# Last mixture layer: dense over all experts, or only the kept pairs in tiles of 128 slots

### Which function is being tuned?

```python
# x: 2048 tokens of 128; E = 8 experts of hidden width F = 512; CAPACITY = 2
logits = xf @ gate_weight.T
scores = softmax(logits, axis=-1).T
k = S * CAPACITY                                   # 4096 of the 16384 (expert, token) pairs
vals, idx = top_k(scores.reshape(-1), k)
eidx, tidx = idx // S, idx % S
gate = zeros((E, S)).at[eidx, tidx].add(vals)      # 0 for a pair that is not kept
h = gelu(einsum('sd,edf->esf', xf, W1) + b1[:, None, :])
y = einsum('esf,efd->esd', h, W2) + b2[:, None, :]
out = einsum('es,esd->sd', gate, y) + gelu(xf @ Ws1 + bs1) @ Ws2 + bs2
x = layernorm(x + out)
```

### What was edited?

The 4,096 kept pairs are listed by expert, each expert's list rounded up to whole tiles of 128 slots, which takes at most 39 tiles. For each tile GpSimd fetches the 128 token rows from a copy in HBM, TensorE turns them, multiplies with the tile's expert (its number is read from SBUF into a register of TensorE and of ScalarE), turns the hidden layer, multiplies down, ScalarE scales by the gates, and GpSimd scatters the 128 rows with an adding DMA into one of two sums in HBM, tiles in turn. At the end both sums are loaded, added, turned back and added to `xT`. The lists are made on the chip by comparisons and matmuls, three tiles at a time.

```diff
+CH_TILES = CHOSEN // P + CH_EXPERTS - 1        # 39
+LIST_TILES = 3
+FETCH_AHEAD = 4
+GOT_RING = 8
+HID_RING = 3
+RESULT_RING = 4
...
+        @block.sync
+            for n in range(2):
+                sp.wait_ge(scattered[n], 16 * ((CH_TILES + 1 - n) // 2))
+            for i in range(B):
+                for n in range(2):
+                    sp.dma_start(y[:, n, i * CT:(i + 1) * CT, :],
+                                 sums_dram[n][0:T, :].rearrange("(p t) c -> p t c", t=TT)
+                                 [:, i * CT:(i + 1) * CT, :]).then_inc(sums_loaded[i], 16)
...
+            def fetch(g):
+                pool.wait_ge(places_listed, g // LIST_TILES + 1)
+                wait(pool, tile_turned, g - GOT_RING + 1)
+                nc.gpsimd.indirect_dma_start(
+                    out=got[:, g % GOT_RING, :], out_offset=None, in_=rows_dram,
+                    in_offset=bass.IndirectOffsetOnAxis(ap=fetch_at[:, g:g + 1], axis=0)) \
+                    .then_inc(fetched[g % GOT_RING], 16)
+            def scatter(g):
+                pool.wait_ge(result_ready, g + 1)
+                wait(pool, scattered[g % 2], 16 * (g // 2))
+                nc.gpsimd.indirect_dma_start(
+                    out=sums_dram[g % 2], out_offset=bass.IndirectOffsetOnAxis(ap=put_at[:, g:g + 1], axis=0),
+                    in_=results[:, g % RESULT_RING, :], in_offset=None, compute_op=ALU.add) \
+                    .then_inc(scattered[g % 2], 16)
...
+            for g in range(FETCH_AHEAD):
+                fetch(g)
+            for g in range(CH_TILES):
+                if g + FETCH_AHEAD < CH_TILES:
+                    fetch(g + FETCH_AHEAD)
+                scatter(g)
...
-            def up(n):
-                i, e = divmod(n, E)
-                for m in range(CH_HT):
-                    wait_up_bank(pe, up_use(n, m))
-                    nc.tensor.matmul(up_ps[up_use(n, m) % UP_BANKS][:, :], w1[:, e, m * P:(m + 1) * P],
-                                     xT[:, cols(i)], start=True, stop=True).then_inc(up_ready, 1)
...
+            def make_list(k):
+                wait(pe, chosen_ready, k + 1)
+                wait(pe, gates_listed, k)
+                for j in range(LIST_TILES):
+                    mine = chosen[:, k % 2, j * P:(j + 1) * P]
+                    nc.tensor.matmul(list_ps[:, j, :], mine, ranks[:, :], start=True, stop=True)
+                    last = nc.tensor.matmul(gates_ps[:, j, :], mine, gatesT[:, :], start=True, stop=True)
+                last.then_inc(list_ps_ready, 1)
+            def expert_of(g):
+                return nc.tensor.value_load(expert[0:1, g:g + 1], min_val=0, max_val=E - 1)
+            def turn(g):
+                pe.wait_ge(fetched[g % GOT_RING], 16 * (g // GOT_RING + 1))
+                wait(pe, tile_kept, g)
+                nc.tensor.transpose(tile_ps, got[:, g % GOT_RING, :], core.ident[:, :]).then_inc(tile_turned, 1)
+            def up(g):
+                pe.wait_ge(places_listed, g // LIST_TILES + 1)
+                e = expert_of(g)
+                pe.wait_ge(tile_kept, g + 1)
+                wait(pe, up_kept, g - 1)
+                nc.tensor.matmul(up_ps[g % 2][:, :], tileT[:, g % 2, :],
+                                 w1[:, bass.ds(e, 1), :], start=True, stop=True).then_inc(up_ready, 1)
+            def turn_hidden(g):
+                pe.wait_ge(up_kept, g + 1)
+                wait(pe, gelu_ready, HT * (g - 1))
+                for m in range(HT):
+                    last = nc.tensor.transpose(hid_ps[g % 2][:, m * P:(m + 1) * P],
+                                               up_sb[:, g % 2, m * P:(m + 1) * P], core.ident[:, :])
+                last.then_inc(hid_turned, 1)
+            def down(g):
+                e = expert_of(g)
+                wait(pe, result_ready, g)
+                nc.tensor.matmul(out_ps, ones[0:1, :], b2[:, bass.ds(e, 1), :], start=True, stop=False)
+                for m in range(HT):
+                    wait(pe, gelu_ready, HT * g + m + 1)
+                    last = nc.tensor.matmul(out_ps, hid[:, g % HID_RING, m * P:(m + 1) * P],
+                                            w2[:, bass.ds(e, 1), m, :], start=False, stop=(m == HT - 1))
+                last.then_inc(down_ready, 1)
...
+            turn(0)
+            for g in range(CH_TILES + 2):
+                if g < CH_TILES:
+                    up(g)
+                if g >= 2:
+                    down(g - 2)
+                if g + 1 < CH_TILES:
+                    turn(g + 1)
+                if g % LIST_TILES == 0 and g // LIST_TILES + 2 < LISTS:
+                    make_list(g // LIST_TILES + 2)
+                if g < CH_TILES:
+                    turn_hidden(g)
...
+            def result(g):          # ScalarE; gelus(g) reads the expert's number too, for the bias
+                wait(act, gates_listed, g // LIST_TILES + 1)
+                act.wait_ge(down_ready, g + 1)
+                if g >= RESULT_RING:
+                    act.wait_ge(scattered[g % 2], 16 * ((g - RESULT_RING) // 2 + 1))
+                nc.scalar.activation(results[:, g % RESULT_RING, :], out_ps, ACT.Copy,
+                                     scale=gate[:, g:g + 1]).then_inc(result_ready, 1)
...
+            choose(0)               # VectorE; place and list_gates turn a list's matmuls into row numbers and gates
+            choose(1)
+            for k in range(2):
+                place(k)
+                list_gates(k)
+            choose(2)
+            keep_tile(0)
+            for g in range(CH_TILES):
+                keep_up(g)
+                if g + 1 < CH_TILES:
+                    keep_tile(g + 1)
+                k = g // LIST_TILES + 2
+                if g % LIST_TILES == 0 and k < LISTS:
+                    place(k)
+                    list_gates(k)
+                if g % LIST_TILES == 1 and k + 1 < LISTS:
+                    choose(k + 1)
```

More of the change, by code:

```diff
@@ L2199 @@
 X_GONE = float(4 * T)
+X_FETCHES = 8
 X_SLOTS = X_EXPERTS * X_CAP
@@ L2595, in sparse_experts @@
     CT = TT // B
-    AHEAD = 8
-    fetched = [core.flag(f"x_fetched{n}") for n in range(AHEAD)]
+    AHEAD = X_FETCHES
+    fetched, scattered = core.sparse_fetched, core.sparse_scattered
     turned = core.flag("x_slots_turned")
@@ L2828, with table_of @@
 TRIES = 3
[L2829 to L2834, removed]
 UP_BANKS = 3
+CH_TILES = CHOSEN // P + CH_EXPERTS - 1
+LIST_TILES = 3
+LISTS = CH_TILES // LIST_TILES
+LIST_SLOTS = LIST_TILES * P
+LISTED = P + 2
+SPARE_ROWS = 2 * P
+FETCH_AHEAD = 4
+GOT_RING = 8
+HID_RING = 3
+RESULT_RING = 4
+def table_of(*sizes):
+    at, table = 0, []
+    for name, size in sizes:
+        table.append((name, at, size))
+        at += size
+    return table
+TABLE = table_of(("iota", LIST_SLOTS), ("slot", CH_TILES), ("first", LISTS), ("full", TT), ("own", LIST_TILES),
+                 ("pair", 2))
+TABLE_SIZE = TABLE[-1][1] + TABLE[-1][2]
 def choice_stage(core, A, xT, out=None):
     nc = core.nc
+    rows_dram = nc.dram_tensor("c_rows", (T, C), F32).ap()
+    sums_dram = [nc.dram_tensor(f"c_sums{n}", (T + SPARE_ROWS, C), F32).ap() for n in range(2)]
     with ExitStack() as mem:
@@ L2900, in choice @@
     kept_ready = core.flag("c_kept_ready")
+    rows_turned = core.flag("c_rows_turned")
+    rows_kept = core.flag("c_rows_kept")
+    rows_stored = core.flag("c_rows_stored")
+    zeroed = core.flag("c_zeroed")
+    sums_zeroed = core.flag("c_sums_zeroed")
+    mask_ready = core.flag("c_mask")
+    ranks_ready = core.flag("c_ranks")
+    counted = core.flag("c_counted")
+    summed = core.flag("c_summed")
+    tiles_ready = core.flag("c_tiles")
+    bounds_ready = core.flag("c_bounds")
+    chosen_ready = core.flag("c_chosen")
+    list_ps_ready = core.flag("c_list_ps")
+    places_listed = core.flag("c_places_listed")
+    gates_listed = core.flag("c_gates_listed")
+    fetched, scattered = core.choice_fetched, core.choice_scattered
+    tile_turned = core.flag("c_tile_turned")
+    tile_kept = core.flag("c_tile_kept")
     up_ready = core.flag("c_up")
+    up_kept = core.flag("c_up_kept")
+    hid_turned = core.flag("c_hid_turned")
     gelu_ready = core.flag("c_gelu")
-    spread_ready = core.flag("c_spread")
-    gated_ready = core.flag("c_gated")
     down_ready = core.flag("c_down")
-    added = core.flag("c_added")
+    result_ready = core.flag("c_result")
+    sums_loaded = [core.flag(f"c_sums_loaded{i}") for i in range(B)]
+    mixed = core.flag("c_mixed")
+    mixed_turned = core.flag("c_mixed_turned")
     with ExitStack() as mem:
-        gates = core.sb(mem, "c_gates", [GATE_ROWS, T])
-        gates_b = core.sb(mem, "c_gates_b", [GATE_ROWS, T], BF16)
         kept = core.sb(mem, "c_kept", [C, T])
@@ L2928, in choice @@
         needed = core.sb(mem, "c_needed", [P, 1])
[L2929 to L2935, removed]
+        mask = core.sb(mem, "c_mask_sb", [P, E, TT])
@@ new lines, in choice @@
+        own_count = core.sb(mem, "c_own_count", [P, 1])
```

(184 more changed lines are left out.)

171 lines of the change are left out of this document (84 added, 87 removed).

### What does the profiler show before the change?

How to read it: one execution, slowest core, us unless ns; L and a number is a source line. 1 busy time by engine, 2 the same in 40 slices (tenths; PEclk the granted TensorE clock), 3 DMA queues, 4 the chain that set the end, 5 groups by cost and what they waited for, 6 DMA issues and landing times. The chain is left out here.

```text
span 1746.0 us, 21822 instructions
## 1 busy us (share of the span) xinstructions
PE 1584.0 (91%) x7528; PEld 683.8 (39%) x7528; DVE 1032.8 (59%) x2172; ACT 930.9 (53%) x1574; POOL 396.8 (23%) x352
## 2 busy tenths in 40 slices
PE   7899999899988988789899877998899988999998
PEld 3344444344333333234343432693222223444443
DVE  6676774111139899957677649443798845533332
ACT  6766667335568887530366750133387874443333
POOL 4111100000158898600022210341121100000000
PEclk9999999999989999999999998999799999999999
DMA  5212210200000000010111092313211203000000
GB/s 153 55 34 52 56 29 2 93 0 0 3 2 5 3 2 5 1 46 1 39 35 26 3 380 62 23 17 121 77 58 58 67 1 119 1 0 0 0 1 24
DMA packets 51492, 72.33 MB, mean 41 GB/s; under 512 B 11050, under 2 KB 44096, under 8 KB 49622
## 3 DMA queue, kind: packets, MB, share of 16 engines
q1 hardware_dynamic: 50102, 69.21, 13.0%
q0 software_dynamic: 1280, 1.73, 1.2%
HBM read 48.30 MB, written 18.12 MB: 38 GB/s over the span
## 5 line engine op out<-in xcount | busy, mean ns | idle before, releaser
L696 ACT ACTIVATE a_probs_sb<-a_t_ps 128x512 f32<-128x512 f32 x512 | 286.8, 596 | 114.3 <-PE a_t_ps L545 72.3
L797 DVE CUSTOM_DVE_ANT_0 a_biased<-a_s_ps,a_bias 128x512 f32<-128x512 f32 x256 | 166.4, 686 | 67.0 <-issue 66.9
L541 PE MATMUL a_t_ps<-a_stack 126*128 126x512 bf16 (+1 forms) x512 | 161.1, 386 | 16.4 <-ACT a_probs_sb L696 5.4
L804 DVE TENSOR_REDUCE a_least_sb<-a_s_ps 128x2 f32<-128x1024 f32 x128 | 153.1, 1221 | 25.6 <-PE a_s_ps L522 24.8
L522 PE MATMUL a_s_ps<-a_stack 96*128 96x512 bf16 (+1 forms) x512 | 149.1, 395 | 12.1 <-DMA a_stack<-a_stacks 7.9
L1595 POOL TENSOR_TENSOR s_dbu<-s_du,s_bs 128x1024 f32<-128x1024 f32 x64 | 152.5, 2392 | 33.1 <-DVE s_h L1675 27.2
L3071 ACT ACTIVATE c_hid<-c_up_ps,c_b 128x512 f32<-128x512 f32 x128 | 87.7, 687 | 129.5 <-PE c_up_ps L2988 126.3
L1675 DVE TENSOR_TENSOR_SCAN s_h<-s_ps,s_dbu 128x1024 f32<-128x1024 f32 x64 | 146.6, 2290 | 14.0 <-ACT s_ps L1458 8.7
L3202 DVE TENSOR_TENSOR c_hid<-c_hid,c_g_ps 128x2048 f32<-128x2048 f32 x32 | 73.1, 2287 | 126.9 <-PE c_g_ps L3006 126.9
L559 PE MATMUL a_o_ps<-a_probs_sb,a_vpad 128*16 128x512 f32 x1024 | 136.0, 604 | 0.1
L1208 PE MATMUL s_ps<-s_hc,ident 128*128 128x512 f32 x256 | 122.2, 600 | 1.3 <-DVE s_hc L1684 1.3
(11 more groups left out here) (488 smaller groups left out, 2635.9 us busy)
## 6 DMA issues: line engine op xcount, KB each, us to landing
x_wu<-in_x_wu SPq DMA_DIRECT2D x2, 4096.0 KB, 17.6
a_stacks<-a_p SPq DMA_DIRECT2D x16, 384.0 KB, 3.3
a_stack<-a_stacks SPq DMA_DIRECT2D x32, 192.0 KB, 4.0
a_stack<-a_stacks SPq DMA_DIRECT2D x64, 96.0 KB, 2.4
a_stacks<-a_p SPq DMA_DIRECT2D x16, 256.0 KB, 2.5
q_q<-q_q SPq DMA_DIRECT2D x32, 128.0 KB, 2.3
x_wd<-in_x_wd SPq DMA_DIRECT2D x2, 2048.0 KB, 33.5
a_rope<-in_a_rope SPq DMA_DIRECT2D x2, 1024.0 KB, 6.0
```

Of the source, the lines that this page charges most:

```text
L541: last = nc.tensor.matmul(out, operand(1, k, pair, e, TURNED_ROWS)[:, t * P:(t + 1) * P], operand(0, k, pair, e, TURNED_ROWS), start=True, ...
L696: nc.scalar.activation(probs[:, y % PROB_RING, e, :], bank("turned", y, e), ACT.Exp, scale=-1.0).then_inc(probs_ready, 1)
L797: nc.vector.tensor_tensor_reduce(out=biased[:, e, :], in0=s_ps[:, 2 * (x % 2) + e, :], in1=bias[:, h, at:at + N], scale=1.0, scalar=3.0e38 ...
L804: nc.vector.tensor_reduce(least[:, k % 2, both], s_ps[:, 2 * (x % 2):2 * (x % 2) + 2, :], axis=AX.X, op=ALU.min).then_inc(least_ready, 1)
```

### How fast was the old version?

| what | value |
|---|---|
| profiled execution | 1747.84 us, span 1746.0 us |
| TensorE matmul busy over the span | 1584.0 us (91%) |
| VectorE / ScalarE / GpSimd busy | 1032.8 / 930.9 / 396.8 us |
| matmuls up of the last layer (L2988), 256 passes | 117.8 us |
| matmuls down of the last layer (L3017), 256 passes | 115.7 us |
| last layernorm and store, from the first piece of the chain of waits at 1731.55 us to the end | 14.5 us |

### What was predicted before the run?

TensorE was taken to bound the expert units. Tiles start at 1514 us; 41 x 4.4 = 180 us leads to 1694, addition 13 us to 1707, layernorm and store 14.5: span 1722. Predicted 1723 us, range 1670 to 1785.

### Did it help?

Faster: a run takes 2.9% less time than it did.

The kernel after takes 1698.12 us (median of 8 runs, 1696.05 to 1698.69), the kernel before 1747.93 us in the same comparison (8 runs): ratio 0.9714, 95% interval 0.9703 to 0.9724. That is 49.8 us less, just over twice the 24 us that were forecast, and the time lies inside the range. The profiled execution has a span of 1697.4 us against 1746.0.

What follows compares the result with a forecast made beforehand.

Steps and rivals of the forecast that it cites:

- Main cause: Expert units: TensorE bounds them, busy 210.48 of 211 us; at most 4,992 slots remain of 16,384 pairs.
- Start of the tiles: Choice known at 1501 us, 9 us of short steps, first fetch landing 3.9 us later: first tile at 1514.
- Length of a tile: Expert tiles: 3.0 us of TensorE's work each, estimated at 4.4 us a tile with the waits.
- list stalls: Expert tiles: a list holds VectorE some 3 us while the next hidden layer waits for its copy.
- register reads: Expert tiles: two expert numbers a tile read on TensorE, for which the forecast had no measured row.
- a fetch that goes only after the scatter five tiles ahead: Expert tiles: a fetch is issued only after that scatter and lands 3.9 us later.
- the 41 steps that the forecast counted: Expert stage: 39 tiles and two steps of draining, 41 x 4.4 = 180 us, to 1694.
- The way to the other side: Expert tiles: waits make a tile take 5.7 us, ending at 1776 us; slower by over 0.2% given 0.31.
- late adding scatters: Expert tiles: adding scatters that land late, one of three possible causes of a 5.7 us tile.
- GpSimd: Expert tiles: one fetch and one scatter at 0.98 + 0.30 us each, 2.6 us a tile, below TensorE.
- The tail: After the tiles: 13 us from last scatter to finished addition, at 1707, then 14.5 us for layernorm and store.

Runs made afterwards that it cites:

- experts fixed: Kernel after with each tile's expert a constant of the program instead of a number read from SBUF: 1692.04 us, ratio 0.9682 to the kernel before.

### Why the gain was foreseen and its size was not

**Main cause: right.** The forecast said that TensorE bounds the experts, that every pair was multiplied whether kept or not, and that TensorE would remain the largest with 4,992 slots in place of 16,384 pairs. Before, TensorE was busy 210.48 of 211 us of the expert units. After, a tile lasts 3.63 us, 39 of them 142 us, with TensorE busy 29.45 of 30 us at full clock. The main cause of the 49.8 us is that: fewer slots through TensorE. The same 128 slots now cost twice as much there (3.63 us, against 230 / 128 = 1.80 us before), but there are 39 such tiles and not 128, so that from the choice of the pairs to the last layernorm the kernel takes 179 us in place of 230; the layernorm behind it is 2.7 us longer. That TensorE sets the time is shown by three runs: with the bias matmul left out (0.40 us of TensorE's work a tile) the kernel was 12.8 us faster, with scatters that do not add (0.6 us of GpSimd's work a tile) 2.5 us, and with 27 tiles in place of 39 it was 45.3 us faster. One tile in three, the one behind a list, is set by VectorE as well: it lasted 3.52 us with the bias matmul and without it.

**Start of the tiles: right, by luck.** The forecast put the first turned tile at 1514 us: 9 us of short steps from the choice of the pairs at 1501, then 3.9 us for a fetch. Its turning started at 1514.2, but the first fetch was issued only at 1511.4, 10.5 us behind the choice, and TensorE turned its rows 2.8 us later: two misses, of 1.5 and 1.1 us, that nearly cancel. The first up matmul then waited until 1518.0, 3.4 us of it for VectorE, which copies the first tile only behind the second list; the forecast had no such wait.

**Length of a tile: this step failed.** The forecast added up 3.0 us of TensorE's work and then set "I estimate 4.4 us a tile", 1.4 us on top, without a sum, for list stalls, register reads and a fetch that goes only after the scatter five tiles ahead. Measured are 3.63 us. Over the 41 steps that the forecast counted this alone is 41 x 0.77 = 32 us, all of the miss and more.

| part of a tile, us | forecast | measured |
|---|---|---|
| TensorE's steps without lists and reads | 2.55 | 3.07 (plain tile, experts fixed) |
| lists, matmuls and stalls | 0.45 and part of 1.4 | 16.5 us / 39 = 0.42 (eleven lists left out) |
| register reads | part of 1.4 | 6.1 us / 39 = 0.16 (experts fixed) |
| fetch and scatter | part of 1.4 | at most 2.5 us / 39 = 0.06 (plain scatters) |

The work itself was taken too small by 0.5 us. From the start of one step to the start of the next the up matmul took 1.06 us in a plain tile instead of 0.83 (the forecast's 0.415 us a pass is a mean over passes of several widths; those 512 wide start 0.43 us apart in the kernel before), the bias matmul 0.41 instead of 0.22, the four down matmuls 0.99 instead of 0.88, the five turnings 0.75 instead of 0.6. The waits were taken too large by 1.2 us: each of them is real but runs almost wholly beside TensorE's work. VectorE does work some 3 us for a list (2.2 us for row numbers and gates, 1.1 us for choosing the next slots), and the next hidden layer does wait for its copy, but most of that falls on steps that TensorE has still ahead of it: of the 1.5 us that a list costs, 1.33 are its matmuls. A fetch landed in 2.7 us (median), not in the 3.9 us of the first fetch of the earlier sublayer, and with four tiles of lead no turning in the kernel after waited for one. Waits that are not in a chain with one another were added as if they were.

**The way to the other side** was a tile of 5.7 us through reads, late adding scatters or list stalls. None came near: by the table the three together are 0.64 us a tile, and most of that is the lists' own matmuls.

**GpSimd: under-sized, without harm.** Its issuing was put at 2.6 us a tile from plain scatters; a scatter that adds takes 1.59 us, not 0.98, which makes 3.17. It stays under TensorE's 3.63, and came through only in the run without the bias matmul, in the last tiles, for which no list is made.

**The tail: under-sized by 5 us.** From the start of the last scatter to the finished addition the forecast took 13 us (13.5 by the rows of the earlier sublayer), measured are 1664.6 to 1679.9, 15.3 us. The layernorm and the store were put at 14.5 us and took 17.5 from there. While the sums are loaded TensorE is busy 4.46 of 15 us, the granted clock of that stretch is 0.53, in the layernorm 0.70; before, the layernorm came right behind a busy TensorE, and its clock there was 0.91. A line of the layernorm by tiles (minimum, median and maximum in ns), in the kernel before and in the kernel after:

```profile
L121 PE MATMUL last_ln_ps_centred<-xT,centre x8: 592/593/667, 1731.6 to 1736.6; 128*128 128x512 f32 x8
...
L121 PE MATMUL last_ln_ps_centred<-xT,centre x8: 592/1038/1193, 1680.2 to 1688.0; 128*128 128x512 f32 x8
```

From the first of these passes to the end, TensorE's busy time grew from 7.58 to 10.40 us, while VectorE's stayed at 2.77 us and ScalarE's went from 8.42 to 8.57. Over all profiled kernels this stretch lasted 14.4 us at a granted clock of 0.90 (the kernel before), 15.6 to 16.4 us at 0.81 to 0.83 (three) and 16.5 to 17.2 us at 0.70 to 0.71 (four, the kernel after among them). So the length goes with the clock; a run with TensorE kept busy through the loading was not made.

Put together: 1722 - 30 (tiles: 150.4 instead of 180 us from the first turned tile to the last scatter) + 2.3 (loading and adding) + 3.0 (layernorm) = 1697 us of span, as measured.

### What carries over to other kernels?

Before waits of several engines are added to the work of the busiest one, ask of each whether that engine stands still in it: here the register reads cost 0.16 us a tile, the lists' waits 0.05 beyond their matmuls, and the fetches and scatters at most 0.06, in a kernel whose down matmuls run two tiles behind its up matmuls and whose fetches run four tiles ahead. Where one engine's steps follow one another almost without a gap, a change is worth about what it takes from that engine, until another engine's work comes through: here 0.33 of 0.40 us a tile, as VectorE's work for a list holds one tile in three, and GpSimd's 3.17 us the last tiles, for which no list is made. Leaving out work that is multiplied by zero pays when the price of finding and moving the rest, here lists, turnings and 29 us of start and end (13.3 from the choice to the first turned tile, 15.3 from the last scatter to the finished addition), is smaller than what is left out; here each slot became twice as dear, and 70% of them went.

### What did the runs show of the hardware?

- An indirect scatter of 128 rows of 512 bytes that adds held GpSimd 1.59 us, one that only writes 0.99 us, a fetch 0.99 us. In the trace of the kernel after only one scatter, near the end, waited for an earlier one to land (1.8 us).
- The row of such a scatter ends before its data has landed: the last one ends at 1664.62 + 1.55 = 1666.17 us, and the load that waits for it is issued at 1667.91. The Trainium skill, page "Perfetto Trace Analysis", section "DMA Instruction — SWDGE (GPSIMD)", says that the profiler ends such an instruction when the last descriptor is written and not when the data has moved; this trace agrees, with 1.74 us between the two.
- The Trainium skill, page "DMA: Bandwidth & Descriptors", section "Anatomy of one DMA — SWDGE (gpsimd) path", gives 2.0 us and the bytes over 436,000 per us for one DMA that GpSimd issues; for a fetch of 64 KB that is an estimate of 2.15 us. This trace has 2.7 us in the median and 2.5 at the least, for rows fetched by number; the measurement decides.
- Reads of an expert number from SBUF into a register, 78 on TensorE and 39 on ScalarE, cost 0.05 us each on the path: with all 117 left out the kernel was 6.1 us faster.
- TensorE's granted clock was lower where it waited: 0.77 while the first list is made (busy 11.43 of 19 us) and 0.53 while the sums are loaded (busy 4.46 of 15 us), against 1.00 while tiles run (29.45 of 30). Behind an idle stretch from 1664 to 1672 us it stood at 0.50, the lower of its two levels, up to the layernorm at 1680.2.
